# The load of x between the fourth and the fifth move of K, and K's moves split eight and eight

### Which function is being tuned?

```python
def modulated_linear(x, s, aff_w, aff_b, w, b):
    style = s @ aff_w.T + aff_b
    w_mod = w[None, :, :] * style[:, None, :]
    demod = rsqrt(sum(w_mod * w_mod, axis=2) + EPS)
    return einsum('bni,boi->bno', x, w_mod * demod[:, :, None]) + b

# layer 0: attention over the 16 heads of each token
kx = modulated_linear(x, s, k_...).reshape(B, N, 16, 32)
A = softmax(einsum('bnhd,bnjd->bnhj', kx, kx) / sqrt(32))
x = x + modulated_linear(einsum('bnhj,bnjd->bnhd', A, kx).reshape(B, N, F), s, o_...)
# layer 1: a weight of rank 30 for each sample
U = (s @ W_dec + b_dec).reshape(B, 513, 30)
param = einsum('bik,kj->bij', U, V)
x = x + einsum('bsd,bde->bse', x, param[:, :-1]) + param[:, -1]
```

### Which lines change?

SyncE makes eight of the sixteen moves of K instead of nine, and GpSimd the other eight instead of seven. In steps 1 to 13 SyncE issues the load of x, with its two waits, after its fourth move instead of after its last. Step 0 has no moves on SyncE, and its load stands where it stood. Step 14 has the moves, eight and eight, and no load.

```diff
-    KS = 9
+    KS = 8
...
             def body(t, r, nxt, cur, prev):
+                def load_x():
+
+                    sp.wait_ge(dve_turned, 2 * (t + 1))
+                    sp.wait_ge(pe_t, 4 * (t + 2))
+                    sp.dma_start(xtok_v, x[Q * (t + 2):Q * (t + 3)].rearrange("q n f -> n q f")).then_inc(x_in, 16)
+
                 if nxt and prev:
...
                     for n in range(KS):
                         k, q = n // Q, n % Q
                         sp.dma_start(group(kq, q, k), group(kn, k, q)).then_inc(k_moved, 16)
-                if t < T - 2:
-
-                    sp.wait_ge(dve_turned, 2 * (t + 1))
-                    sp.wait_ge(pe_t, 4 * (t + 2))
-                    sp.dma_start(xtok_v, x[Q * (t + 2):Q * (t + 3)].rearrange("q n f -> n q f")).then_inc(x_in, 16)
+                        if n == 3 and t < T - 2:
+                            load_x()
+                if t < T - 2 and not prev:
+                    load_x()
```

### What did one profiled run look like?

The page is one execution under the profiler, slowest core; times in us unless marked ns, Lnnn a source line. Parts: engine busy times, 40 slices in busy tenths (PEclk is TensorE's granted clock), DMA queues, the critical chain, the costliest instruction groups (busy, mean ns, idle before and its releaser), DMA issues.

```text
span 723.8 us, 19052 instructions
## 1 busy us (share of the span) xinstructions
PE 662.0 (91%) x7582; PEld 551.4 (76%) x7582; DVE 541.7 (75%) x1244; ACT 491.5 (68%) x1156; POOL 175.3 (24%) x318
## 2 busy tenths in 40 slices
PE   5986967999999999999997999999999999898866
PEld 5665835878888888888886888887888888787655
DVE  1518905788879797979796779888888978796943
ACT  4752734878777877878695668686877787783540
POOL 5060055122222222222204040313122222222020
PEclk9998989999999999999999999999999999999889
DMA  8977477645363627281807263645545362816041
GB/s 232 347 207 240 118 194 204 187 139 169 118 191 105 202 71 238 60 247 52 255 24 201 85 192 116 177 132 154 154 130 178 111 198 60 248 55 194 1 133 58
DMA packets 73672, 111.77 MB, mean 154 GB/s; under 512 B 14196, under 2 KB 39876, under 8 KB 71664
## 3 DMA queue, kind: packets, MB, share of 16 engines
q1 hardware_dynamic: 63568, 85.43, 38.3%
q0 software_dynamic: 10016, 25.13, 13.3%
HBM read 40.26 MB, written 20.97 MB: 85 GB/s over the span
## 4 chain that ended last, share of the span: by engine, by line
PE 57%; ACT 14%; DMA 12%; SPq 9%; DVE 4%; issue 3%; POOL 1%; DVEq 0%; POOLq 0%; ACTq 0%
PE Wp L489 19%; PE Wp L638 11%; PE Gp L589 7%; DMA arena<-in_x_dram 6%; SPq L307 6%; ACT arena L837 4%; PE Wp L599 4%; ACT hi L809 3%; PE Gp L666 3%; PE Wp L566 3%; PE Wp L453 2%; ACT hi L860 2%; SPq L334 2%; PE Wp L679 2%; DMA arena<-kp 2%
## 5 line engine op out<-in xcount | busy, mean ns | idle before, releaser
L391 POOL DMA_DIRECT2D arena<-arena x114 | 66.8, 593 | 340.9 <-ACT arena L837 316.0
L638 PE MATMUL Wp<-hi,w_hi 128*128 128x512 f32 x256 | 101.8, 397 | 13.8 <-DVE lo L1074 7.5
L1056 DVE SCALAR_TENSOR_TENSOR lo<-Wp,par,hi 128x128 fp32r<-128x128 f32 x240 | 65.8, 343 | 57.6 <-ACT hi L809 57.6
L638 PE MATMUL Wp<-hi,w_lo 128*128 128x512 f32 x256 | 101.1, 395 | 0.0
L638 PE MATMUL Wp<-lo,w_hi 128*128 128x512 f32 x256 | 101.0, 395 | 0.0
L837 ACT ACTIVATE arena<-Wp,bias,par 128x128 f32<-128x128 f32 x240 | 88.1, 458 | 18.2 <-PE Wp L489 16.0
L489 PE MATMUL Wp<-hi,w_hi 128*128 128x512 f32 x240 | 94.7, 395 | 0.0
L489 PE MATMUL Wp<-hi,w_lo 128*128 128x512 f32 x240 | 93.5, 390 | 0.0
L489 PE MATMUL Wp<-lo,w_hi 128*128 128x512 f32 x240 | 93.4, 389 | 0.0
L1074 DVE SCALAR_TENSOR_TENSOR lo<-arena,par,hi 128x128 fp32r<-128x128 f32 x256 | 71.4, 345 | 22.1 <-ACT hi L860 22.0
L905 ACT ACTIVATE arena<-Gp 128x512 f32<-128x512 f32 x64 | 37.7, 598 | 70.5 <-PE Gp L666 63.3
(11 more groups left out here) (110 smaller groups left out, 1129.6 us busy)
## 6 DMA issues: line engine op xcount, KB each, us to landing
arena<-arena POOLq DMA_DIRECT2D x258, 64.0 KB, 3.0
arena<-in_x_dram SPq DMA_DIRECT2D x16, 1024.0 KB, 6.0
out_dram<-arena SPq DMA_DIRECT2D x64, 256.0 KB, 4.1
arena<-arena SPq DMA_DIRECT2D x254, 64.0 KB, 2.6
arena<-in_L_cond_W_dec_dram SPq DMA_DIRECT2D x64, 240.0 KB, 6.9
arena<-kp SPq DMA_DIRECT2D x30, 256.0 KB, 5.3
arena<-kp POOLq DMA_DIRECT2D x30, 256.0 KB, 5.8
u_scratch<-arena SPq DMA_DIRECT2D x4, 1024.0 KB, 8.0
```

The lines of the kernel that those rows point to most:

```text
L391: pool.dma_start(group(kq, q, k), group(kn, k, q)).then_inc(k_moved_pool, 16)
L638: last = pe.matmul(w_bank(m), a[1][:, i, m * P:(m + 1) * P], b[:, i, :], start=(i == 0 and n == 0), stop=(i == KT - 1 and n == 2))
L1056: last = dve.scalar_tensor_tensor(out=lo[:, i, c], in0=w_bank(i)[:, c], scalar=factor(n, SK, i, q), in1=hi[:, i, c].bitcast(f32), op0=ALU. ...
```

### What were the times without the change?

| what | value |
|---|---|
| median of three runs | 724.72 us |
| the profiled execution's own time | 725.59 us |
| its span in the trace | 723.8 us |
| PE busy | 662.0 us (91%) |
| DVE busy | 541.7 us (75%) |
| ACT busy | 491.5 us (68%) |
| POOL busy | 175.3 us (24%) |
| DMA, mean | 154 GB/s |

### What did the forecast say?

The prediction took PE as the limit in the middle steps, with small interruptions: minus 7 us for x, plus 4 to 5 given back by kp, about minus 2.5 us, so 722 us, range 715 to 732.

### What happened to the run time?

Slower: a run takes 3.9% more time than it did.

The kernel with the change takes 756.63 us (median of six runs, 751.97 to 758.61), against 725.72 us for the kernel before on the same chip (721.44 to 730.97): a ratio of 1.0388, 95% interval 1.0354 to 1.0423. It is slower by 30.9 us, which lies outside the range of 715 to 732 us. The profiled execution has a span of 750.2 us.

A forecast was written before the change was run, and what follows sets the result against it.

The forecast's parts named there:

- The gain through x: At PE's wait for x before its turn: five moves leave the load's front, about 3 us, saving at most about 7 us.
- the sum: Whole-kernel total: minus 7 us for x, plus 4 to 5 given back by kp, about minus 2.5 us, giving 722 us.
- The copy to kp is delayed by 1 to 1.5 us: At VectorE's copy of K: load lands near 427.5, moves behind it near 428, delaying the copy 1 to 1.5 us.
- Only the moves behind the load on SyncE's queue: In SyncE's queue: four moves now stand behind a 1 MB load, landing near 428; GpSimd has eight.
- The slack is about used up: Before the scores: placing ends at 435.5 or 436 against scores started at 436.56, so x's gain is partly lost.
- The term of 4 to 5 us given back by kp: At the scores, which wait for kp: the delayed copy and placing return 4 to 5 us of x's gain.
- The way to the slower side: Moves behind the load land 2 to 3 us late, costing about 1 us net in 13 steps: 737 us; slower chance 0.20.
- long placing of 7.01 us: Placing of K in one step before, cited as the pattern for copy and placing going onto the chain in 13 steps.

### Why was the prediction wrong?

The main cause of the outcome is that the load of x now starts while moves of K are still to be issued, 2.5 us after K is out (its fourth output) instead of 6.3. A move issued while the 1 MB load is in flight takes about 6 us to land instead of 2.5, on whichever queue it is, and the copy to kp, which feeds the scores, waits for the last of the sixteen. The copy starts 11.0 us after K is out in one middle step, instead of 8.2; VectorE waits 43.1 us over 13 steps for SyncE's moves, and PE's waits for kp rise from 3.8 to 25.6 us. That the time of the load is what counts is shown by runs that change little else:

| start of the load after K is out, one middle step | variant | time |
|---|---|---|
| 1.2 and 1.3 us | from ScalarE | 761.9 and 760.3 us |
| 2.5 us | the change | 756.6 us |
| 2.5 us | early, but nine and seven | 755.3 us |
| 2.5 and 6.0 us | in two halves of 512 KB | 745.5 us |
| 4.4 us | ahead of SyncE's last move | 746.5 us |
| 5.1 us | behind SyncE's last move | 715.0 us |
| 5.1 us | from ScalarE, held back | 716.2 us |
| 6.3 us | kernel before, nine and seven | 725.7 us |

Point by point:

- *The gain through x was at most about 7 us.* PE's wait for x did vanish, so the bound as such held for the waits. But the sum booked it as a gain of the change as a whole, and the runs show that the split alone has it: with eight moves on SyncE and the load behind them the kernel took 715.0 us, and PE waited 0.3 us for x. The early place had nothing left to win.
- *The copy to kp is delayed by 1 to 1.5 us.* This is the step that failed, by its size. The copy waited 2.8 us in one middle step and 3.3 us in the mean over 13 steps. The load was taken to land after 6 us, as it does alone, with the four moves just behind. It took 7.0 us in that step, landing 1.4 us before the last move, which SyncE could issue only 3.6 us after the load. So late in the step a move still took 4.9 us.
- *Only the moves behind the load on SyncE's queue were reckoned with.* GpSimd's moves, on a queue of their own, took 6.2 us as well. With the load on ScalarE's queue, where no move stands behind it at all, the kernel took 761.9 us.
- *The slack is about used up, so what is gained at x is partly lost at the scores.* The direction was right: the copy now leads the chain in all 13 steps. The slack was some 1.5 us (in one step before, the scores began 9.98 us after the copy; after, 8.48 us). A delay of 2.8 to 3.3 us is that slack and as much again: (3.3 - 1.5) x 13 is about 23 us, and PE's waits for kp rose by 21.8. A late copy also holds up the part of the first layer that VectorE does next, for which PE waits 10.1 us instead of 2.4. The term of 4 to 5 us given back by kp was thus at least 29.5 us (21.8 + 7.7) by PE's waits, and some 38 us (30.9 + 7.0) if the sum is to give the measured time.
- *The way to the slower side* (the moves land 2 to 3 us late, and the copy and the placing go onto the chain in all 13 steps) was the way it went, with waits of 2.5 to 4.7 us. It was given 1 us net for each step, 737 us; it measured 30.9 / 13 = 2.4 us for each. It had been given a chance of 0.20.
- *The split was not priced.* By itself it is worth 11.4 us. Of this about 4 us can be seen in one step of the profiled execution of before: GpSimd began its moves 3 us late there, and that step took 41.4 us from scores to scores instead of 37.1. The same step is late by as much with the load early and nine and seven (755.3 us), and in none of the traces with eight and eight; why is not shown. The rest lies in the waits for x (7.0 us against 0.3).

That late step already held the size that was missing. It is in the trace of before:

```profile
375.49 5.58 SPq L307 DMA_DIRECT2D arena<-arena  x9
...
378.61 3.94 POOL L391 DMA_DIRECT2D arena<-arena  x7 [24.26 <-issue]
...
381.17 0.54 SPq L312 DMA_DIRECT2D arena<-in_x_dram  x1
...
388.13 1.23 DVE L1132 COPY kp<-arena 128x2048 f32<-128x2048 f32 x1 [4.41 <-issue]
```

GpSimd's last two moves were issued after the load at 381.17, and they took up to 6.0 us to land, against 2.1 us for its first. The copy started 12.7 us after K was out (375.47) and had waited 4.4 us. The prediction used this step for its long placing of 7.01 us and passed over the moves.

Not only the reports of the moves are late, but their bytes. In one middle step of the change, where K was out at 430.74 and the load started at 433.27, GpSimd's last three moves were issued by 435.2. This is what the queues moved in the 3 us that followed (q1 is SyncE's, with the load, and q0 GpSimd's; packets, MB, share of the 16 DMA engines):

```profile
q1 hardware_dynamic: 354, 0.72, 84.5%
q0 software_dynamic: 5, 0.00, 1.0%
```

From 438.2 to 442 us, q0 moved 0.20 MB, which is those three moves. The same holds in 12 of the 13 steps: from 4.5 to 7.5 us after K is out q0 began at most one packet of data, and with the split alone it began 37 to 49 in the same stretch.

The Trainium skill bears on this in "DMA: Bandwidth & Descriptors", section "Queues, rings and completion order": the write that reports a DMA as done lands only after every earlier write from the same DMA engine, across its queues. That fits GpSimd's 64 KB moves taking 6.2 us beside SyncE's load of 7.0 us. By that rule alone, though, the bytes of the moves would be on time and only the reports late. Here the bytes came late too, so the order of completion is at most a part of the cause. Why the bytes of one queue wait behind those of another stays open.

### What carries over to other kernels?

Before a large load is moved ahead of small transfers that something waits for, look for a place in the trace where such a transfer was already issued beside a large one, on any queue, and take its landing time rather than the usual one. A set of small transfers is as late as its last, so it is the order of the load against the last of them that counts: here 0.7 us decided over 31 us. Even out the number of small transfers on the two queues first, and let the load start directly behind them: this had all the gain (11.4 us) and none of the cost.

### What was not expected of the hardware?

- Transfers on one queue slowed those on two others: SyncE's 64 KB moves went from a median of 2.5 us to 6.9 us, and GpSimd's from 2.4 to 6.7, with a 1 MB load on ScalarE's queue early in their time. With the load on SyncE's queue, GpSimd's queue moved next to no bytes for 3 us.
- A DMA issued from ScalarE started 0.94 us before three activations that stand ahead of it in the program (435.41 against 436.35). Its place behind them did not hold it back; a wait on a semaphore did.
- Loads of 512 KB took 6.2 us to land (median) beside the moves, not much less than one of 1 MB in the same place (7.3 us) and more than one of 1 MB issued behind the moves (5.6 us).
